# Eight projection tiles per chunk, run as four and four

## The edit

In chunks 4 to 15 the first four of the chunk's eight projection tiles are emitted between the preparation part and the group part, and the other four after the group part, ahead of the two small VectorE copies that close the chunk. The tiles, their order and their buffers stay as they were; so do the 32 tiles after chunk 15.

```diff
@@ -583,6 +583,11 @@
                    lambda e, g=g: e.tensor_tensor(t["sqa8"][g], t["sq2"], t["sq3"], ALU.add)],
                waits=[f"rotq.{c}.{g}"])
 
+        if c >= 4:
+            _ts = (c - 4) // 4
+            _j0 = 8 * ((c - 4) % 4)
+            for _j in range(_j0, _j0 + 4):
+                emit_p5_jtile(_ts, _j)
         for g in range(KVH):
             gr = g % 2
             hs = slice(g * 128, (g + 1) * 128)
@@ -655,15 +660,16 @@
                 emit_pass2(c, g - 2, cr)
         emit_pass2(c, KVH - 2, cr)
         emit_pass2(c, KVH - 1, cr)
+        if c >= 4:
+            _ts = (c - 4) // 4
+            _j0 = 8 * ((c - 4) % 4)
+            for _j in range(_j0 + 4, _j0 + 8):
+                emit_p5_jtile(_ts, _j)
         op("V", f"sbf.{c}", lambda e: e.tensor_copy(t["Sbf"], t["S"]),
            waits=[f"sadd.{c}.{KVH-1}"])
         op("V", f"p4odone.{c}", lambda e: e.tensor_copy(t["qt2"][:, 0:1], t["qtil3"][0][:, 0:1]),
            waits=[f"oev.{c}.{KVH-1}", f"oev.{c}.{KVH-2}"])
-        if c >= 4:
-            ts = (c - 4) // 4
-            j0 = 8 * ((c - 4) % 4)
-            for j in range(j0, j0 + 8):
-                emit_p5_jtile(ts, j)
+
```

## What the kernel has to compute

```python
xn = layernorm(x)                                # x: (8, 2048, 4096) f32
q, k, v = xn @ Wq, xn @ Wk, xn @ Wv              # 32 query heads, 8 kv heads, head size 128
o_lin = gla_scan(softmax(q), softmax(k), v, log_sigmoid(k) / 16)
y = sliding_window_attn(rope(q), rope(k), v)     # window 64
s = (0.5 * y + 0.5 * o_lin).astype(bf16) @ Wo
g = silu(xn @ W0.T + b0 + masked_lora(xn, A, B))
out = x + s * g
```

## The kernel as it stood

| | |
|---|---|
| median of 2 runs (lowest, highest) | 6642.59 us (6633.98, 6651.19) |
| profiled execution, its own time | 6609.11 us |
| its span, slowest core | 6607.6 us (all cores 6560.9 to 6607.6) |
| busy share of the span: PE, DVE, ACT, POOL | 64%, 21%, 19%, 6% |
| chain that ended last: PE, DMA, ACT, DVE | 45%, 25%, 12%, 9% |
| of it DMA bigA<-g_sp and DMA bigA<-bigA (the transpose) | 9% and 9% |
| L381 (Wo projection) idle before, for DMA bigA<-wo | 415.6 us |
| chunks 4 to 15 lie at about | 3700 to 6120 us |
| the last 32 tiles lie at about | 6120 to 6607 us |

### Its profile

The page is one execution under the profiler, slowest core; times in us unless marked ns, Lnnn a source line. Parts: engine busy times, 40 slices in busy tenths (PEclk is TensorE's granted clock), DMA queues, the critical chain, the costliest instruction groups (busy, mean ns, idle before and its releaser), DMA issues.

```text
span 6607.6 us, 54374 instructions; the slowest of 8 cores (6560.9 to 6607.6 us)
## 1 busy us (share of the span) xinstructions
PE 4228.9 (64%) x18464; PEld 1760.1 (27%) x18464; DVE 1384.4 (21%) x2344; ACT 1244.1 (19%) x1790; POOL 372.6 (6%) x368
## 2 busy tenths in 40 slices
PE   0047787777799999999644544564446544565655
PEld 0022333333368444444211111121112111121222
DVE  2212222222210000000144332233222332223111
ACT  4420000000001000000244332123212332123000
POOL 0000000000000000000000000000000000000111
PEclk9998998889999999999756666777677666766888
DMA  5454434444343333333300246634565346634998
GB/s 149 134 99 91 91 82 99 93 93 93 89 82 58 58 57 58 58 58 58 50 15 15 49 66 105 99 64 70 84 101 83 67 67 104 99 63 67 147 146 137
DMA packets 821746, 544.02 MB, mean 82 GB/s; under 512 B 241248, under 2 KB 757600, under 8 KB 819296
## 3 DMA queue, kind: packets, MB, share of 16 engines
q0 software_dynamic: 460576, 320.89, 31.4%
q1 hardware_dynamic: 225216, 186.09, 11.2%
q10 hardware_dynamic: 135680, 33.57, 3.2%
HBM read 634.83 MB, written 92.27 MB: 110 GB/s over the span
## 4 chain that ended last, share of the span: by engine, by line
PE 45%; DMA 25%; ACT 12%; DVE 9%; issue 5%; ACTq 3%; SPq 1%; DVEq 1%; POOLq 0%; POOL 0%
PE pb L326 13%; PE pb L210 13%; DMA bigA<-g_sp 9%; DMA bigA<-bigA 9%; DMA pool<-maskt 4%; PE pb L272 3%; PE pb L299 3%; ACTq L160 2%; PE pb L239 2%; PE pWo L381 2%; DMA pool<-q_sp 1%; DVE bigA L393 1%; DVE bigA L402 1%; ACT pool L245 1%; ACT pool L619 1%
## 5 line engine op out<-in xcount | busy, mean ns | idle before, releaser
L381 PE MATMUL pWo<-bigA 128*128 128x512 bf16 x4096 | 995.4, 405 | 485.3 <-DMA bigA<-wo 415.6
L210 PE MATMUL pb<-bigA,pool 128*128 128x512 bf16 x4096 | 932.0, 387 | 134.0 <-ACT pool L245 133.2
L326 PE MATMUL pb<-bigA,pool 128*128 128x512 bf16 x4096 | 884.2, 379 | 0.0
L381 PEld LDWEIGHTS pWo<-bigA 128*128 128x128 bf16 x4096 | 414.1, 103 | 1061.3 <-issue 660.3
L227 DVE TENSOR_TENSOR pool<-pb,pool 128x512 bf16<-128x512 f32 x512 | 354.3, 692 | 1161.5 <-PE pb L239 689.9
L210 PEld LDWEIGHTS pb<-bigA,pool 128*128 128x128 bf16 x4096 | 398.5, 99 | 673.1 <-issue 235.4
L326 PEld LDWEIGHTS pb<-bigA,pool 128*128 128x128 bf16 x4096 | 400.8, 98 | 483.3
L478 DVE TENSOR_TENSOR_SCAN pool<-onesf_sb,pool 128x128 f32<-128x128 f32 x128 | 54.4, 425 | 1473.8 <-ACT pool L476 1462.3
L245 ACT ACTIVATE pool<-pb,b_sb 128x512 f32<-128x512 f32 x128 | 87.9, 687 | 1347.7 <-PE pb L239 1347.7
L390 ACT COPY bigA<-pWo 128x512 f32<-128x512 f32 x128 | 74.9, 585 | 1388.3 <-PE pWo L381 1371.3
L495 PE MATMUL pb<-pool,ones_sb 128*128 128x512 bf16 x16 | 9.4, 585 | 465.5 <-ACT pool L492 465.5
(11 more groups left out here) (112 smaller groups left out, 3437.0 us busy)
## 6 DMA issues: line engine op xcount, KB each, us to landing
bigA<-wo POOLq DMA_DIRECT2D x64, 2048.0 KB, 17.6
pool<-maskt POOLq DMA_DIRECT2D x128, 512.0 KB, 4.4
pool<-x SPq DMA_DIRECT2D x16, 2048.0 KB, 8.2
pool<-w0t POOLq DMA_DIRECT2D x16, 2048.0 KB, 17.0
g_sp<-pool SPq DMA_DIRECT2D x128, 256.0 KB, 3.0
pool<-wq POOLq DMA_DIRECT2D x16, 2048.0 KB, 16.1
bigA<-x POOLq DMA_DIRECT2D x128, 256.0 KB, 6.2
bigA<-g_sp SPq DMA_DIRECT2D x128, 256.0 KB, 5.2
```

Source lines behind the costliest of these rows:

```text
L210: ii = e.matmul(pb[bk][:], wb[:, k, j2 * 128:j2 * 128 + 128], xn[:, k, ts * 512:(ts + 1) * 512], start=(k == 0), stop=False)
L326: ii = e.matmul(pb[4 + it % 2][:], wb[:, k, j2 * 128:j2 * 128 + 128], xn[:, k, ts * 512:(ts + 1) * 512], start=(k == 0), stop=(k == 31))
L381: ii = e.matmul(t["pWo"][:], wb[:, k, j2 * 128:j2 * 128 + 128], bass.AP(t["bigA"][:].tensor, k * 1024 + off, [[32 * NT, 128], [1, 512]]), ...
```

## Forecast, written ahead of the run

The prediction took a DMA loop, not TensorE, to bound the tiles: 106.5 to 99.0 us a chunk, 2 us added, about 3 us taken away, 8 us over 12 chunks, about 95 us, giving 6550 us, range 6500 to 6625.

## Timing with the edit

The kernel now needs 1.9% less time.

The change makes the kernel faster: the time is 0.9807 of that before, 95% interval 0.9728 to 0.9886. Laid on the 6642.59 us of before, that is 6514 us (6462 to 6567).

The account below looks back on a forecast made before the run.

Parts of the forecast that it names:

- a loop through DMA: Tiles of chunks 4 to 15: g load queued behind the store before, multiply, transpose, add; TensorE matmuls need only 7.07 us a tile.
- Leaving the wait for Wo out of the sum: TensorE's waits for Wo loads, 71.7 us in 600 us, were not subtracted again, since they run beside the loop.
- both blocks of Wo for a batch arrive in the parts between: With four and four, both Wo blocks a batch needs can arrive while the engines are in the parts between.
- later pair: Tile pairs after the first, 27.9, 29.0 and 28.1 us before the change, slowed by a 2 MB Wo load after each pair.
- a first pair of 21.6 us and a later pair of 27.9 us: Each batch of four tiles: 49.5 us, together 99.0 instead of 106.5 us a chunk.
- The saving, 8 us a chunk and 95 us in all: Chunks 4 to 15: sum of the terms, 8 us a chunk over 12 chunks, about 95 us.
- The terms as written, 7.5 less 2 and plus 3: Per chunk: tiles 99.0 instead of 106.5 us, 2 us added for the first tile, about 3 us taken away at the border.
- The first tile of the first batch: After a part with TensorE little used, it costs about 9.2 instead of 7.1 us, adding 2 us.
- The overlap at the border: At the new border TensorE does first scores while VectorE waits for g and the last transpose, saving about 3 us.
- The other side: Wo loads collide as often as before, and the second border's fill and drain adds about 6 us a chunk: 6715 us.
- Just under 2%: Whole-kernel saving; chances: faster by over 2% 0.21, within 2% 0.73, slower by over 2% 0.06.

## Review

### Why the prediction was right in its mechanism, and where it missed

The main cause of the gain: with eight projection tiles in a row, three 2 MB loads of Wo run beside them in each chunk, with four and four only two, and each stretches the loop that sets the tiles' pace. The loop is: load of g, multiply, DMA transpose, add, store, and then the next load of g. A "distance" below is the time from one tile's store to the next; a "fill" is the time from the chunk's k load, or from the last store of the first batch, to the first store of the next batch. All are means over eight cores and chunks 5 to 14. With the Wo loads cut to 1/32 and the eight tiles left in a row, the kernel took 0.9584 of its time, and the seven distances of a chunk fell from 90.7 to 66.0 us. With the same cut in the split kernel the chunk took 185.2 us against 185.7 us unsplit: without the loads the split gains next to nothing.

The account, per chunk, from four kernels, unsplit and split, each with full and with cut Wo loads:

| | us |
|---|---|
| cost of the loads in the distances, unsplit: 90.7 - 66.0 | 24.7 |
| the same, split: 68.9 - 55.4 | 13.5 |
| gain from fewer loads beside the tiles | 11.2 |
| gain of the split without the loads: one distance less (10.6), one fill more (10.1) | 0.5 |
| more cost of the loads in the fills: (132.1 - 129.4) - (119.8 - 119.3) | -2.2 |
| sum, for 9.3 measured as the chunk's length (210.9 to 201.6); the rest is rounding | 9.5 |

Point by point:

- That the tiles are bound by a loop through DMA and not by TensorE was right. With all loads kept but no matmul waiting for one, the chunk stayed at 211.5 us, and the 71.7 us that TensorE had waited for Wo (in 600 us) turned into 77.4 us of waiting for ScalarE's copy out of PSUM. Leaving the wait for Wo out of the sum was right as well: it fell by 200.6 us over the whole kernel (415.6 to 215.0 us), while the twelve chunks became 112 us shorter by the mechanism above.
- That both blocks of Wo for a batch arrive in the parts between was only half so. One of the two loads that a batch issues still runs beside its second pair, and the distances show it: 14.6 and 14.7 us, one in each batch. The sum had counted this load in its "later pair".
- Each batch was forecast as a first pair of 21.6 us and a later pair of 27.9 us, 49.5 us together. In the chunk that was read of the kernel after, a batch took 48.9 and 49.6 us, but as 23.6 + 25.2 and 24.7 + 24.9 us: the total was met because two errors of 2 to 3 us cancelled, which is luck.
- The saving, 8 us a chunk and 95 us in all, was somewhat low. The terms as written, 7.5 less 2 and plus 3, give 8.5 us. All eight tiles were read from one chunk of 219.9 us, where the mean over cores and chunks is 210.9 us. Against these means the saving in distances is 90.7 - 68.9 = 21.8 us for about 20 taken, and the second fill costs 132.1 - 119.8 = 12.3 us for about 11 taken (12.4 for the fill, 2 for the cold tile, less 3 for the overlap). The chunk gained 9.3 us, 112 us in 12.
- The first tile of the first batch, after a part with few matmuls, was forecast at 9.2 us; it took 8.39 us against 7.07 us. TensorE's granted clock was 0.50 (1.2 GHz) up to 2 us into the tile and 1.00 (2.4 GHz) from 4 us on.
- The overlap at the border was taken as 3 us and was less. In the chunk that was read, the first four matmuls of the group part do start at 4355.5 us, 16 us before the batch's last add ends at 4372.3 us, but they are 1.1 us of work, and the next matmul waits 14.95 us for ScalarE.
- The other side, in which the loads collide as often as before and the second fill comes on top, for 6715 us, did not come: in the kernel after two of a chunk's eight transposes were issued beside a Wo load, in the kernel before three.
- "Just under 2%" is not what the sum says: 95 us of 6642.59 us are 1.4%. Measured were 1.9% (1.1% to 2.7%).

What failed is the absolute time, 6550 us in a range of 6500 to 6625 us, and the step that failed is its base. The saving was taken from 6642.59 us, the median of two executions (6633.98 and 6651.19 us), as if they gave the kernel's level, and no term or width of the range stood for executions that take longer. Ten executions of the kernel before took 6633.98 to 7045.26 us, 6953.16 us in the median, and eleven of the kernel after took 6509.70 to 6997.39 us, 6861.28 us in the median, far above the range. The ratio was forecast as 6550 / 6642.59 = 0.986 and measured as 0.9807 (0.9728 to 0.9886); from the base that was taken this is 6514 us, inside the range.

The Trainium skill, "DMA: Bandwidth & Descriptors", section "Issuing engines are not separate DMA queues", says that transfers started by different engines run on the same 16 DMA engines and interleave. The trace agrees: the Wo load is issued by GpSimd, the transpose by ScalarE, the g load by SyncE, and beside a load the transpose was waited for 9.05 instead of 2.89 us.

What stays open: the 2.2 us by which the full loads cost more in the fills of the split kernel; why the Wo loads of two cores were slower in the last 32 tiles of the profiled execution; and, since the cut to 1/32 takes away bytes and packets of the load alike, which of the two sets its price.

### What to carry to other kernels

Where a tile loop is paced by a chain of small transfers, a large prefetch beside it costs by what it adds to that chain, and the wait of TensorE for the prefetch may be only a shadow of it: look at which wait would still stand if the other were gone. Splitting a run of such tiles lets the load that is issued at the end of each batch run beside the work that follows, where no tile waits for a transfer. It costs one fill of the tile's chain for each further batch, here about 10 to 12 us, against about 8 us for the load that no longer collides plus one distance of 9 us. And before an absolute time is forecast, ask how many executions stand behind the base; a ratio is the safer forecast.

### What the runs showed that was not expected

- With eight tiles in a row, a 2 MB load of about 18 us stretches mainly one distance of the loop, from 9.3 to between 15 and 17 us, and within it mainly the wait for the transpose (2.9 to about 9 us); the next distance is about 11 us. Three collisions cost 24.7 us a chunk.
- With all eight tiles moved between the preparation and the group part, the next chunk's k load was issued a whole group part ahead, and the fill fell from 119.8 to 116.1 us; the chunk was 205.4 us instead of 210.9 us although its distances stayed at 88.7 us. Only part of it is left in the time (ratio 0.9951, interval 0.9898 to 1.0004), as in the last chunk the group part runs behind the tiles: the stretch up to the end of the last 32 tiles grew from 426.2 to 463.2 us.
